# A fused graph layer and graph attention on eight cores: three 512 KB loads get memory of their own, and the last stretch is put in another order

## The edit

The three degree chunks of the small tiles (512 KB each) go, under semaphores of their own, into `y`, the memory of layer 0's sums, once the sums of rows 0 to 11 have been read, and no longer through `raw`. The two natural items of the large rows stand ahead of own chunk 5 in the list, not behind it; the second half of the inside adjacency (`sc`) is loaded ahead of them. SyncE issues the three degree loads after the wait for natural item 2. On TensorE own chunk 5's product, the small transposes and the small scores move; on ScalarE a few copies and exponentials; on VectorE the counting of the three chunks follows own chunk 7, and the normalising of the small tiles comes ahead of a reduction. The number of operations is the same but for 4 fewer filler products.

```diff
-    STREAM += chunk("own", DG, SMALL[:2]) + [("natural", i, h) for i, h in NATURAL[:QT]] + chunk("own", DG, SMALL[2:])
-    STREAM += degrees_of(DG) + [("natural", i, h) for i, h in NATURAL[QT:]]
+    STREAM += chunk("own", DG, SMALL[:1]) + [("natural", i, h) for i, h in NATURAL[:QT]] + chunk("own", DG, SMALL[1:])
+    STREAM += [("natural", i, h) for i, h in NATURAL[QT:]]
+    LATE_AT = STREAM.index(("own", DG, DG + 1))
+    OWN_DEGREES_AT = STREAM.index(("natural",) + NATURAL[QT])
-    INSIDE_AT = [STREAM.index(("degree", DG + 1, 2)), STREAM.index(("own", DG, DG + 1))]
+    INSIDE_AT = [STREAM.index(("degree", DG + 1, 2)), STREAM.index(("natural",) + NATURAL[0])]
...
+        def own_degrees(k):
+            return y[:, GT * k:GT * (k + 1), :].rearrange("p t f -> p (t f)").rearrange("p (q w) -> p q w", q=QT)
...  SyncE
+                    if n == LATE_AT:
+                        sp.dma_start(xk[:, DT:DT + QT, :], x[DG, :, 0:QT, :]).then_inc(late_loaded, 16)
+                        sp.dma_start(bvs[:], bv[None, :].to_broadcast((P, F))).then_inc(late_loaded, 16)
+                    if n == OWN_DEGREES_AT:
+                        sp.wait_ge(resid, DT - GT)
+                        for k, (_, c, _) in enumerate(OWN_DEGREES):
+                            sp.dma_start(own_degrees(k), adj_t[c, DG, :, 0:QT, :]).then_inc(own_degrees_loaded[k], 16)
...
-                    elif kind == "degree" and g == DG:
-                        sp.dma_start(slot[:, 0:QT, :], adj_t[r, g, :, 0:QT, :]).then_inc(raw_loaded[n % RAW], 16)
...  TensorE
                 own_second(DG)
-                own_second(DG + 1)
                 transpose_keys(DG - 1)
-                keep_busy(O_BANK, tT_hi[:, 0, 0:P], tT_hi[:, 0, :], 20)
+                keep_busy(O_BANK, tT_hi[:, 0, 0:P], tT_hi[:, 0, :], 16)
                 keys_and_scores(DG - 1)
                 pe.wait_ge(scores, 6)
                 query_constants(CONST_BANK, 0, (kT_hi, kT_lo)).then_inc(const_ps, 1)
+                own_second(DG + 1)
                 own_second(DG + 2)
                 own_second(DG + 3)
...
+                    if i == 1:
+                        small_transposes()
                     if i == 3:
-                        small_transposes()
-                    if i == 5:
                         pe.wait_ge(sT_lo_ready, 1)
                         query_products(OWN_BANK, (sT_hi, sT_lo), st_ps)
-                small_scores()
+                    if i == 5:
+                        small_scores()
...  ScalarE
                 rows_hi(0)
-                rows_hi(1)
                 keys_hi(DG - 1)
                 exp_outside(0)
                 exp_outside(1)
+                rows_hi(1)
...
-                    if i in (3, 4):
-                        rows_hi(i - 1)
-                hi(sT_hi[:], ...)
-                nc.scalar.copy(sn[:, :, 0:F], xk[:, DT:DT + QT, :]).then_inc(sn_hi_ready, 1)
-                exp_outside(QT)
-                queries_hi(OWN_BANK, stT_hi, st_ps, st_hi_ready)
+                    if i in (2, 3):
+                        rows_hi(i)
+                    if i == 4:
+                        hi(sT_hi[:], ...)
+                        nc.scalar.copy(sn[:, :, 0:F], xk[:, DT:DT + QT, :]).then_inc(sn_hi_ready, 1)
+                    if i == 5:
+                        exp_outside(QT)
+                    if i == 6:
+                        queries_hi(OWN_BANK, stT_hi, st_ps, st_hi_ready)
                 exp_outside(QT + 1)
+                exp_outside(QT + 2)
                 hi(uT_hi[:], ...)
-                exp_outside(QT + 2)
                 exp_outside(QT + 3)
...  VectorE
-                    if item == ("own", DG, DG + 1):
                         dve.wait_ge(inside_loaded, 32 * QT)
                         for e in range(QT):
                             make_scores(2, e)
...
-                    if item == ("degree", DG + 2, DG):
-                        probs_lo(0)
-                        probs_lo(1)
+                for k in range(len(OWN_DEGREES)):
+                    count_own(k)
+                probs_lo(0)
+                probs_lo(1)
...
                 residuals(range(DT, DT + QT), ...)
                 probs_lo(2)
                 probs_lo(3)
+                normalise(range(DT, DT + QT), DG + 1, own_normed)
                 outside_small(0)
                 probs_lo(4)
-                normalise(range(DT, DT + QT), DG + 1, own_normed)
+                lo(sT_lo[:], ...)
                 probs_lo(5)
                 probs_lo(6)
-                lo(sT_lo[:], ...)
+                queries_lo(OWN_BANK, stT_lo, stT_hi, st_hi_ready, st_lo_ready)
                 probs_lo(7)
                 outside_small(1)
-                queries_lo(OWN_BANK, stT_lo, stT_hi, st_hi_ready, st_lo_ready)
                 outside_small(2)
```

More of the change, by code:

```diff
@@ L77, in gnn_then_graph_attention @@
     LAST = [max(k for k, (r, _) in enumerate(ORDER) if r == c) for c in range(DG)]
-    OWN_DEGREES = [n for n in places("degree") if STREAM[n][2] == DG]
-    COUNTED = [n for n in places("product", "own", "degree") if STREAM[n][2] <= DG and n not in OWN_DEGREES]
+    OWN_DEGREES = degrees_of(DG)
+    COUNTED = [n for n in places("product", "own", "degree") if STREAM[n][2] <= DG]
     DEGREES = [n for n in COUNTED if STREAM[n][0] != "product"]
@@ L258, in gnn_then_graph_attention @@
         own_ready = sem("own_ready")
+        own_degrees_loaded = [sem(f"own_degrees_loaded{k}") for k in range(len(OWN_DEGREES))]
         own_counted = sem("own_counted")
@@ L380, in load_wait @@
                 return counted, COUNTED.index(before) + 1
-            if before in OWN_DEGREES:
-                return own_counted, OWN_DEGREES.index(before) + 1
             return own_ready, STREAM[before][2] + 1
@@ L418, in _ @@
                             sp.dma_start(xk[:, GT * group:GT * (group + 1), :], x[group]).then_inc(x_loaded, 16)
+                    if n == LATE_AT:
[5 more added lines that the diff above has]
+                            sp.dma_start(own_degrees(k), adj_t[c, DG, :, 0:QT, :]).then_inc(own_degrees_loaded[k], 16)
                     if n in INSIDE_AT:
-                        if n == INSIDE_AT[1]:
-                            sp.dma_start(xk[:, DT:DT + QT, :], x[DG, :, 0:QT, :]).then_inc(late_loaded, 16)
-                            sp.dma_start(bvs[:], bv[None, :].to_broadcast((P, F))).then_inc(late_loaded, 16)
                         half = slice(INSIDE_AT.index(n) * DN // 2, (INSIDE_AT.index(n) + 1) * DN // 2)
@@ L1053, in _ @@
                         nc.scalar.activation(outw[:, 0:QT], dm[:, 0:QT], ACT.Exp).then_inc(out_exp, 1)
-                    if i in (3, 4):
-                        rows_hi(i - 1)
-                hi(sT_hi[:], ps[:, OWN_BANK, :].rearrange("p (k w) -> p k w", k=KT), sT_ps, 1, sT_hi_ready)
-                nc.scalar.copy(sn[:, :, 0:F], xk[:, DT:DT + QT, :]).then_inc(sn_hi_ready, 1)
-                exp_outside(QT)
-                queries_hi(OWN_BANK, stT_hi, st_ps, st_hi_ready)
+                    if i in (2, 3):
+                        rows_hi(i)
+                    if i == 4:
+                        hi(sT_hi[:], ps[:, OWN_BANK, :].rearrange("p (k w) -> p k w", k=KT), sT_ps, 1, sT_hi_ready)
+                        nc.scalar.copy(sn[:, :, 0:F], xk[:, DT:DT + QT, :]).then_inc(sn_hi_ready, 1)
[3 more added lines that the diff above has]
+                        queries_hi(OWN_BANK, stT_hi, st_ps, st_hi_ready)
                 exp_outside(QT + 1)
+                exp_outside(QT + 2)
                 hi(uT_hi[:], ps[:, U_BANK, :].rearrange("p (k w) -> p k w", k=KT), pu_done, 2 * DG, u_hi_ready)
-                exp_outside(QT + 2)
                 exp_outside(QT + 3)
@@ L1181, in degrees, with count_own @@
                         ts(tiles, tiles, 0.0, None, ALU.not_equal).then_inc(degree_edges, 1)
[L1182 to L1186, removed]
+                def count_own(k):
+                    _, c, _ = OWN_DEGREES[k]
+                    item = own_degrees(k)
+                    dve.wait_ge(own_degrees_loaded[k], 16)
+                    for q in range(QT):
+                        last = ts(item[:, q, :], item[:, q, :], 0.0, None, ALU.not_equal, ALU.add,
+                                  accum_out=degp[:, DT + q, c:c + 1])
+                    last.then_inc(own_counted, 1)
                 def outside(n, j, i, half):
@@ L1407, in _ @@
                 probs_lo(3)
+                normalise(range(DT, DT + QT), DG + 1, own_normed)
                 outside_small(0)
                 probs_lo(4)
-                normalise(range(DT, DT + QT), DG + 1, own_normed)
+                lo(sT_lo[:], ps[:, OWN_BANK, :].rearrange("p (k w) -> p k w", k=KT), sT_hi[:], sT_hi_ready, 1, sT_lo_ready)
                 probs_lo(5)
                 probs_lo(6)
-                lo(sT_lo[:], ps[:, OWN_BANK, :].rearrange("p (k w) -> p k w", k=KT), sT_hi[:], sT_hi_ready, 1, sT_lo_ready)
```

(2 more changed lines are left out.)

## The computation

```python
def _L0(x, adj, W, b):                       # x: 4096 x 256, adj: 4096 x 4096, mostly 0
    A = (adj != 0).astype(x.dtype)
    return A @ (x @ W + b) / jnp.sum(A, axis=0)[:, None]

def _L1(x, b, edge, ptr, Wq, bq, Wk, bk, Wv, bv):      # b = edge = adj
    graph_id = jnp.searchsorted(ptr, jnp.arange(4096), side='right') - 1
    mask = graph_id[:, None] == graph_id[None, :]
    q, k, v = x @ Wq.T + bq, x @ Wk.T + bk, x @ Wv.T + bv
    a = jnp.where(mask, q @ k.T / 16, 0.0)
    scores = (a + b + edge) * jnp.where(mask, 1.0, -1e6)
    return (jax.nn.softmax(scores, axis=-1) * mask) @ v

x = layernorm(x + _L0(x, adj, W0, b0))
x = layernorm(x + _L1(x, adj, adj, ptr, Wq, bq, Wk, bk, Wv, bv))
```

## The kernel as it stood

| | |
|---|---|
| Time, median of 3 runs | 270.21 us (269.59 to 270.99) |
| Span of the profiled execution (slowest core) | 265.0 us |
| Spans of the 8 cores | 256.5 to 265.0 us |
| TensorE busy | 232.7 us, 88% |
| VectorE busy | 163.0 us, 62% |
| ScalarE busy | 146.9 us, 55% |
| HBM read | 70.78 MB |

### One profiled run, no edit

The page is one execution under the profiler, slowest core; times in us unless marked ns, Lnnn a source line. Parts: engine busy times, 40 slices in busy tenths (PEclk is TensorE's granted clock), DMA queues, the critical chain, the costliest instruction groups (busy, mean ns, idle before and its releaser), DMA issues.

```text
span 265.0 us, 4601 instructions; the slowest of 8 cores (256.5 to 265.0 us)
## 1 busy us (share of the span) xinstructions
PE 232.7 (88%) x1782; PEld 226.9 (86%) x1782; DVE 163.0 (62%) x287; ACT 146.9 (55%) x375; POOL 53.2 (20%) x58
## 2 busy tenths in 40 slices
PE   7399999999999999999399999988793996779980
PEld 7498999999999999999399998988793996679970
DVE  2359797335541671334448896577575965998754
ACT  2347628914996572498876458252621679258410
POOL 1039999100000000000003300003014300660011
PEclk9779999999979999999979999999998899999797
DMA  5999999999999979999999998999699559930001
GB/s 115 287 335 291 272 314 334 333 341 352 314 315 324 339 244 331 315 335 338 346 346 341 319 343 324 331 329 331 247 295 294 184 141 249 333 142 1 2 28 61
DMA packets 14878, 71.67 MB, mean 270 GB/s; under 512 B 1922, under 2 KB 5250, under 8 KB 7810
## 3 DMA queue, kind: packets, MB, share of 16 engines
q1 hardware_dynamic: 14850, 71.31, 82.5%
HBM read 70.78 MB, written 0.52 MB: 269 GB/s over the span
## 4 chain that ended last, share of the span: by engine, by line
PE 39%; DMA 24%; DVE 21%; ACT 9%; POOL 3%; issue 2%; SPq 1%; DVEq 0%; POOLq 0%; ACTq 0%
PE ps L638 19%; DMA raw<-in_adj_t 16%; PE ps L582 10%; ACT counted_edges L962 6%; DMA raw<-in_adj_own 5%; PE ps L654 3%; DVE least L1193 3%; DMA raw<-in_x_t 2%; DVE xk L1210 2%; PE ps L589 2%; DVE at L1132 2%; DVE xk L1230 2%; DVE raw L1181 2%; DVE xT_lo L1124 2%; DVE xstats L1213 2%
## 5 line engine op out<-in xcount | busy, mean ns | idle before, releaser
L638 PE MATMUL ps<-hid,at 128*128 128x256 f32 x1024 | 126.0, 285 | 7.9 <-DVE at L1132 7.7
L638 PEld LDWEIGHTS ps<-hid,at 128*128 128x128 f32 x1024 | 124.7, 194 | 8.9 <-issue 4.7
L1132 DVE TENSOR_SCALAR at<-raw 128x2048 fp32r<-128x2048 f32 x32 | 40.9, 1277 | 41.8 <-DMA raw<-in_adj_t 32.6
L962 ACT ACTIVATE counted_edges<-raw 128x512 uint8<-128x512 f32 x66 | 40.8, 620 | 28.4 <-DVE raw L1181 28.0
L962 ACT ACTIVATE counted_edges<-at 128x512 uint8<-128x512 f32 x72 | 44.6, 621 | 19.9 <-DVE at L1132 19.1
L524 POOL TENSOR_TENSOR rstd<-xmean,consts 128x4 f32<-128x4 f32 (+1 forms) x5 | 3.7, 733 | 161.3 <-DVE xmean L1216 161.3
L487 POOL TENSOR_TENSOR hid<-hsum,hid 128x512 fp32r<-128x512 f32 x16 | 29.6, 1886 | 16.0 <-ACT hid L930 16.0
L1181 DVE TENSOR_SCALAR raw<-raw 128x2048 f32<-128x2048 f32 (+1 forms) x17 | 20.3, 1192 | 12.6 <-DMA raw<-in_adj_t 12.4
L654 PE MATMUL ps<-hid,own_at 128*128 128x256 f32 x128 | 18.8, 313 | 4.2 <-DVE own_at L1176 4.2
L654 PEld LDWEIGHTS ps<-hid,own_at 128*128 128x128 f32 x128 | 18.2, 220 | 4.4 <-DVE own_at L1176 4.4
L582 PE MATMUL ps<-w_hi,xT_hi 128*128 128x256 f32 x64 | 14.5, 310 | 4.8 <-DVE xT_lo L1124 4.7
(11 more groups left out here) (178 smaller groups left out, 304.5 us busy)
## 6 DMA issues: line engine op xcount, KB each, us to landing
raw<-in_adj_t SPq DMA_DIRECT2D x49, 1024.0 KB, 10.4
raw<-in_adj_own SPq DMA_DIRECT2D x6, 1024.0 KB, 12.6
raw<-in_x_t SPq DMA_DIRECT2D x8, 512.0 KB, 10.2
raw<-in_adj_t SPq DMA_DIRECT2D x6, 512.0 KB, 8.7
xk<-in_x SPq DMA_DIRECT2D x4, 512.0 KB, 6.6
sc<-in_adj_own SPq DMA_DIRECT2D x4, 512.0 KB, 9.9
out<-y SPq DMA_DIRECT2D x2, 256.0 KB, 2.7
w_in<-in_W SPq DMA_DIRECT2D x1, 256.0 KB, 3.1
```

What stands on the lines that cost most here:

```text
L638: last = nc.tensor.matmul(ps[:, bank + t // 2, (t % 2) * F:(t % 2 + 1) * F], at[:, k % AT, q, t * P:(t + 1) * P], hid[:, GT * g + q, half ...
L962: last = nc.scalar.activation(counted_edges[:, q, :], edges[:, q, :], ACT.Copy, accum_out=degp[:, GT * g + q, r:r + 1])
L1132: ts(at[:, k % AT], raw[:, n % RAW], 0.0, None, ALU.not_equal).then_inc(at_ready, 1)
```

## Measured

New time over old: 1.0316, so slower.

The changed kernel took 278.81 us (median of 7 runs, 276.61 to 280.67) against 270.55 us for the kernel before on the same chip, a ratio of 1.0316 with a 95% interval of 1.027 to 1.0362. The prediction was 266.0 us.

What follows compares the result with a forecast made beforehand. It took the last 75 us as bound by a chain through the small rows' divisor, behind the third degree chunk's load. Gains of 3.8 - 1.2 + 1 and some 0.5, about 4 us, gave 266.0 us (263.0 to 269.3, 8 in 10).

Steps and rivals of the forecast that it cites:

- VectorE's stretch from the end of the counts to the weighted keys: VectorE from the counting's end to the weighted keys' low part at 243.9 us: hardly idle, moves as a block with the counting.
- about 0.5 us of gain: Small tiles' chain: normalising ahead of the 2.2 us reduction starts it earlier, adding some 0.5 us to the sum.
- 1 us of idle time that should close: VectorE's stretch between the counting and the weighted keys' low part: about 1 us of idle time closes, a gain.
- a possible loss of up to 2 us: ScalarE: two exponentials put ahead of the weighted keys' high part could cost up to 2 us; not in the sum.
- Counts 3.8 us earlier: Counting of the third degree chunk: ends near 221.5 us instead of 225.3, a gain of 3.8 us.
- the second natural exponential end 2.5 us earlier: Exponential of the second natural item: ends near 211.5 us instead of 214.0, with the dense stretch brought forward.
- the mis-sized term: Three degree loads issued together: each takes today's 8.7 to 9.5 us, so the last lands near 220.5 us.
- The named way to the other side: Degree chunks queue behind 2 MB of natural items, TensorE's rounds start 2 us later: 272.5 us; slower by over 0.5%: 0.06.
- The end behind the weighted keys' low part: The last 18.5 us, behind the weighted keys on ScalarE and VectorE: claimed unchanged.
- Moving the two first low parts behind the counts: VectorE behind the counting: two low parts of 0.6 us each now follow it, a loss of 1.2 us.

## Looking back

### Why the prediction was wrong

**Main cause.** The new order of the last rounds costs 7.7 us of the 8.3 us by which the changed kernel is slower (278.81 against 270.55 us). Applied alone to the kernel before it gave 276.83 us against 269.1 (ratio 1.0286, 1.0225 to 1.0348); taken out of the changed kernel, it left 270.03 us against 269.1 (1.0038, 1.0006 to 1.0069). What it lengthens is the way from the small tiles' degree sum to the low part of the weighted keys: 18.6 us before, 24.8 us after, 26.4 us with the order alone, 19.0 us with the order put back (means over the cores).

**The step that failed.** The prediction took VectorE's stretch from the end of the counts to the weighted keys as a block of work with hardly any idle time, said that reordering leaves VectorE's total the same, and gave the new order about 0.5 us of gain beside 1 us of idle time that should close. The new order measured 7.7 us of loss. The prediction counted the work and not what runs in whose shadow. Three pieces had been placed well, and the change undid all three:

- *Normalising ahead of the reduction.* It starts 3.0 us sooner behind the degree sum but takes 4.8 us instead of 2.2, because GpSimd's two key subtractions (4.76 us) run then and both end together. From the degree sum to the end of the normalising it is 8.5 us before and 8.1 us after: 0.4 us gained. The 2.27 us reduction and a 0.68 us low part, which had run beside GpSimd unhindered, now follow. The Trainium skill, in "SBUF — State Buffer", under "Who interferes with whom", says that `tensor_scalar` in a two-port mode contends with GpSimd for a shared port pair and that `tensor_reduce` never does; the traces agree, with 4.84 us for two tiles beside the subtractions, 1.37 us for four with GpSimd idle, and 2.27 us in both places for the reduction.
- *TensorE's fixed order.* The small transposes moved from behind round 3 to behind round 1 while their input came only 0.4 us sooner, so TensorE stood still for it (1.8 to 3.1 us on the cores after, 5.9 to 7.5 us with the new order alone, 1.7 to 1.9 us before) and rounds 2 to 7 waited too. The small scores went ahead of the last two rounds. From the small transposes to the end of the last round it is 7.8 us on each core before and 14.9 us in the mean after (14.2 to 16.8). On the slowest core after that is two more rounds (2.9 us), two groups of transposes (0.9 us) and the scores (2.6 us), 6.4 us in all; on others and with the order alone the lower clock behind the standstill adds to it (2.56 against 1.43 us for a round).
- *The wait before the split.* Behind the small queries VectorE has a low part and two reductions, not one, and ScalarE an exponential of 2.1 us ahead of the weighted keys' copy. The prediction named this exponential as a possible loss of up to 2 us and put nothing for it in its sum. It is 9.3 us from the small queries' low part to the weighted keys' low part on every core, 4.2 us before.

These aren't terms of a sum. Each alone reaches nearly the same late moment, so removing one uncovers the next. With the normalising put back it fell to 2.25 us but the way stayed at 26.0 us, held by TensorE. With the weighted keys' copy put back ahead of the exponential the time was 273.86 us (ratio 1.0197), so something was gained, but the wait had shrunk by only 0.7 us, since TensorE's last round ended there, and the way from the degree sum stayed at 24.9 us; where that gain comes from isn't shown. TensorE's half of the order alone, and the other two engines' half alone, each made the way at least as long as both together (30 to 32 and 27.4 to 27.8 us on four cores with a granted clock of 0.89 to 0.94, whose part in it isn't separated). An even split of the 7.7 us among the engines therefore can't be given, and none is claimed.

**Counts 3.8 us earlier: wrong too, but cheap.** The prediction had the second natural exponential end 2.5 us earlier and the three degree loads, issued together behind it, land as fast as one does now. The first part came about in the main: with the new loads and the old order the exponential ended at 210.5 us in the mean, 212.5 before. It could have been more: the normalising of four large tiles, brought forward with it, now meets a key subtraction on five of the eight cores and takes 3.4 to 3.5 us, not 1.37. The second part did not come about. The prediction read the third load as the one that had waited for the exponential. In fact the first of the three was issued 3.2 to 3.5 us ahead of the exponential's end, and the second and the third together behind it, so the 9.5 us from issue to landing were already those of the last of two. Now all three, 1.5 MB, are behind it and land one after another, after 6.5, 9.4 and 12.5 us on the slowest core, against 6.2 and 9.5 us for the two before. That is the mis-sized term: 12.5 us, where 8.7 to 9.5 us were taken. (By those 8.7 to 9.5 us themselves the last would land at 220.6 to 221.4 us, and not "near 220.5", so the 3.8 us were the favourable end.) The counts end 12.9 us after the exponential instead of 10.2: 2.0 us gained and 2.7 us lost, and in the time +0.38%, against an expected gain of about 4 us. The new memory had freed these loads from their slots, but their place in SyncE's list kept them behind the exponential's wait. Issued early instead, ahead of own chunk 6, they were there in time, but that chunk took up to 23 us to land and the counts ended at 225.5 us in the mean, no earlier than the 223.3 us with the loads behind the exponential (one profiled execution each).

In the trace of the changed kernel itself the counts end at 225.5 us in the mean, 2.2 us later than with the old order put back, though the order moves nothing ahead of them. The two traces are of separate jobs, and why they differ there stays open.

**The named way to the other side** was that the loads queue and the counting ends where it did, for 272.5 us. The loads do queue, each behind the one before it, but with +1.0 us and no more: the counting ended at 223.3 us in the mean, 222.6 before. It named the delay of TensorE's rounds only through the first low parts, and not through the new places of the small pieces, where the loss was.

**What held.** The end behind the weighted keys' low part was said to be unchanged: 17.7 us before and 18.0 us after in the mean. Moving the two first low parts behind the counts was said to cost 1.2 us, and from the end of the counts to the degree sum it is 0.1 us before and 1.1 us after.

### What to carry to other kernels

A stretch in which an engine has no idle time isn't a block that can be reordered freely: note for each piece what runs beside it on the other engines, and whether it can run beside it. Moving a consumer earlier in an engine's fixed order pays only if its input comes earlier as well; otherwise everything behind it in that order waits too. Giving a load memory of its own frees it only if its place in the issuing engine's list moves too, and then to a gap in the DMA's traffic, not in front of a more urgent load.

### What the runs showed of the hardware

VectorE's `tensor_scalar` on two tiles of 128x256 takes an estimated 0.7 us, half of the 1.37 us measured for four tiles with GpSimd idle, and was stretched to 4.84 us beside GpSimd's two subtractions; four tiles beside one subtraction took 3.4 to 3.5 us; the reduction of 128x2048 took 2.27 us beside them and away from them. With TensorE idle for 7.37 us its granted clock fell to 0.50 (1.2 GHz), and it was still 0.50 from 234 to 238 us, when the work had begun again: 12 products took 2.56 us instead of 1.43; an order that makes TensorE wait is paid twice.

Of 512 KB loads issued together behind a quiet stretch, on the slowest cores, two landed after 6.2 and 9.5 us, three after 6.5, 9.4 and 12.5 us: each further one cost some 3 us. Another of 512 KB took 23 us when 1.5 MB was put before it, with the core's DMA engines 97 to 99% busy at only 232 to 295 GB/s from 192 to 216 us. The Trainium skill, in "HBM Reference", under "Specifications (TRN2)", says that two cores share a domain's bandwidth and gives about 358 GB/s for each; these stretches stayed below that, and no run here shows what held them there.
